# The wait for GpSimd's blanks, behind the idle products ahead of the second attention, and 22 of them in place of 24

### Which function is being tuned?

```python
def reference(x, ...):
    h = _L0_tok_ref(x, L0_tok_w, L0_tok_b)                 # 16 x 179 x 192
    h = h + _L0_attn_ref(_layernorm(h), ...)
    h = h + _L0_ffn_ref(_layernorm(h), ...)                # the first feed-forward
    h = h + _L1_attn_ref(_layernorm(h), ...)               # the second attention
    h = h + _L1_ffn_ref(_layernorm(h), ...)
    return h

# in _L1_attn_ref
def fake_quant_sym8(x):
    scale = jnp.maximum(jnp.max(jnp.abs(x)) / 127.0, 1e-08)    # over all tokens of all images
    q = jnp.clip(jnp.round(x / scale), -128.0, 127.0) * scale
    return x + jax.lax.stop_gradient(q - x)
xq = fake_quant_sym8(x)
Q = (xq @ Wq + bq).reshape(B, N, H, D).transpose(0, 2, 1, 3)
K = (xq @ Wk + bk).reshape(B, N, H, D).transpose(0, 2, 1, 3)
V = (xq @ Wv + bv).reshape(B, N, H, D).transpose(0, 2, 1, 3)
```

### What does the change do?

The wait for `qv_blank` goes from ahead of the first batch of idle products to behind the wait for `x_maxed`, directly ahead of the turn. The first batch has 22 products in place of 24. The other waits and the second batch of 9 stay as they are.

```diff
             pe.wait_ge(w1_ready, 1)
             pe.wait_ge(w1_loaded, 16 * 21)
-            pe.wait_ge(qv_blank, 4)
             pe.wait_ge(small1, 2)
             pe.wait_ge(y_step, B - 1)
-            warm_up(24)
+            warm_up(22)
             pe.wait_ge(f_added, B)
             pe.wait_ge(n3_step, B - 2)
             warm_up(9)
             pe.wait_ge(x_maxed, 1)
+            pe.wait_ge(qv_blank, 4)
             pe.transpose(bank_k0[:, 0:128], x_max[:, 0:1].to_broadcast([128, 128]), ident[:, :]).then_inc(x_alled, 1)
             warm_up(9)
             xq_turn(0)
```

### What does the profiler show before the change?

The page is one execution under the profiler, slowest core; times in us unless marked ns, Lnnn a source line. Parts: engine busy times, 40 slices in busy tenths (PEclk is TensorE's granted clock), DMA queues, the critical chain, the costliest instruction groups (busy, mean ns, idle before and its releaser), DMA issues. The chain is left out here.

```text
span 1279.6 us, 44047 instructions
## 1 busy us (share of the span) xinstructions
PE 1081.3 (85%) x18872; PEld 824.9 (64%) x18875; DVE 1072.5 (84%) x2070; ACT 996.7 (78%) x902; POOL 857.4 (67%) x932
## 2 busy tenths in 40 slices
PE   4967878888788788788878877998999999998796
PEld 3644655666566566566656655997567777776595
DVE  8889999999999999999999998588566777788342
ACT  3489999999999999999999999686345555544242
POOL 3099899898889889888988989676011223334354
PEclk9999999999999999999999999998999999999898
DMA  5799999940000000000000000110000200002451
GB/s 161 237 360 359 358 340 330 335 135 11 11 2 11 10 10 4 11 11 2 12 10 3 11 11 3 50 26 1 2 3 3 69 20 19 19 14 62 133 156 45
DMA packets 78547, 107.84 MB, mean 84 GB/s; under 512 B 6963, under 2 KB 76489, under 8 KB 78356
## 3 DMA queue, kind: packets, MB, share of 16 engines
q1 hardware_dynamic: 67894, 91.62, 21.9%
q0 software_dynamic: 5360, 8.02, 2.0%
q10 hardware_dynamic: 5104, 5.43, 1.5%
HBM read 18.32 MB, written 83.85 MB: 80 GB/s over the span
## 5 line engine op out<-in xcount | busy, mean ns | idle before, releaser
L1031 ACT ACTIVATE work<-work 128x2864 f32<-128x2864 f32 (+1 forms) x272 | 681.3, 2598 | 4.9 <-POOL work L452 4.7
L452 POOL TENSOR_TENSOR work<-shared 128x1253 f32<-128x1253 f32 (+1 forms) x272 | 612.1, 2268 | 79.2 <-PE psum L2074 68.0
L2074 PE MATMUL psum<-work,ws_place 128*32 128x179 f32 x8640 | 395.2, 322 | 138.0 <-ACT work L1031 112.9
L452 DVE TENSOR_TENSOR work<-psum,shared 128x1611 f32<-128x1611 f32 (+3 forms) x288 | 488.0, 1722 | 1.0 <-PE psum L2074 0.4
L2074 PEld LDWEIGHTS psum<-work,ws_place 128*32 128x32 f32 x8640 | 269.3, 111 | 229.6 <-ACT work L1031 174.4
L2279 PE MATMUL psum<-shared 32*32 32x179 f32 (+1 forms) x3456 | 99.1, 326 | 1.2 <-DVE peaks L1682 0.7
L1407 DVE SCALAR_TENSOR_TENSOR p_sb<-psum,bs_col,s_top 128x358 f32<-128x358 f32 x144 | 82.1, 570 | 15.0 <-PE psum L2086 0.2
L920 POOL DMA_INDIRECT xs_dram<-w_store,slot_i x24 | 28.5, 1188 | 81.0 <-DVE slot_i L1782 74.8
L2086 PE MATMUL psum<-ident,p_sb 128*128 128x128 f32 x416 | 77.7, 294 | 1.1 <-ACT pt_region L1017 1.1
L1404 DVE TENSOR_REDUCE s_top<-psum 128x2 f32<-128x358 f32 x144 | 71.5, 496 | 5.5 <-PE psum L2074 5.4
L2086 PEld LDWEIGHTS psum<-ident,p_sb 128*128 128x128 f32 x416 | 43.5, 142 | 42.3 <-issue 33.4
(11 more groups left out here) (445 smaller groups left out, 2023.7 us busy)
## 6 DMA issues: line engine op xcount, KB each, us to landing
xs_dram<-pad_row SPq DMA_DIRECT2D x23, 3088.0 KB, 28.6
pt_region<-xs_dram SPq DMA_DIRECT2D x19, 193.0 KB, 2.4
pt_region<-xs_dram ACTq DMA_DIRECT2D x19, 193.0 KB, 2.8
xs_dram<-pad_row SPq DMA_DIRECT2D x1, 2895.0 KB, 28.4
pt_region<-v_sb SPq DMA_DIRECT2D x22, 96.0 KB
work<-in_x SPq DMA_DIRECT2D x2, 768.0 KB, 9.8
work<-in_x ACTq DMA_DIRECT2D x2, 768.0 KB, 12.5
work<-in_L_ffn_W2T SPq DMA_DIRECT2D x1, 1536.0 KB
```

The lines of the kernel that those rows point to most:

```text
L452: ins = eng.tensor_tensor(dst[:, a * KEEP:e * KEEP].rearrange("p (u s) -> p u s", s=KEEP), k[:, h * KP:h * KP + KEEP].unsqueeze(1).to_broa ...
L1031: act.activation(a, a, ACT.Tanh).then_inc(tanh_done, 1)
L2074: ins = pe.matmul(bank_s[p % 2][32 * quad:32 * quad + 32, at:at + KEEP], ws_place[:, j, :], arg_slot(n)[:, u * KEEP:(u + 1) * KEEP], start ...
```

### How fast was the old version?

| | before |
|---|---|
| median of 3 runs | 1282.94 us (1281.63 to 1284.97) |
| profiled execution | 1281.29 us, its span 1279.6 us |
| TensorE matmul busy | 1081.3 us (85%) |
| VectorE busy | 1072.5 us (84%) |
| ScalarE busy | 996.7 us (78%) |
| GpSimd busy | 857.4 us (67%) |
| mean granted TensorE clock | 0.982 |

### What was predicted before the run?

The prediction took TensorE's idle products, queued behind the wait for GpSimd's blanks and ahead of x_max's turn, as the bound. The turn coming 3.4 us earlier gave 1282.94 - 3.4 = 1279.5 us, range 1277.8 to 1281.6.

### Did it help?

Run time stayed within half a per cent, down by 0.39%.

The changed kernel takes 1277.93 us (median of six runs, 1277.01 to 1280.34) where the kernel before, run beside it, takes 1283.18 us (1281.63 to 1284.97). The ratio is 0.9961 with a 95% interval of 0.9951 to 0.9971, so 3.7 to 6.3 us were gained. The forecast of 1279.5 us had the sign and held the time in its range, 0.13 us above the low end; it gave 3.4 us of gain where 5.2 were measured. Its largest chance, 0.51, went to a change within 0.3%; the measured one is 0.39%.

A forecast was written before the change was run, and what follows sets the result against it.

The forecast's parts named there:

- Its largest chance, 0.51: Whole kernel: time within 0.3% of the kernel before, chance 0.51; faster by over 0.3% had 0.41, slower 0.08.
- what ended last: Ahead of the second attention: TensorE's 33 idle products end last, not VectorE's norms; VectorE idles 4.04 us until near 901.6.
- the moved wait costs nothing: Behind x_max: the wait for GpSimd's blanks has been met for 5 us there and costs nothing.
- the shift is kept: Behind the turn: same chain, then TensorE is the full engine, so nothing swallows the turn's shift of about 3.4 us.
- the clock under the products: Idle products from 889.3 us: with the same clock rise, 31 take about 8.5 us and end at 897.8, level with x_max.
- 33 products took 8.9 us: Idle products before the change: ran from about 892.4 to 901.3 us, first part at clock 0.50, rest at 1.00.
- this floor, 3.6 us: At the turn: if the clock rises sooner, x_max bounds the gain at about 3.6 us.
- The strongest way to slower: Idle products: half clock lasts through all 31, ending near 902.6 us; projections late and at half speed, about 1286 us.

### Why was the prediction right in sign and too small in size?

**The main cause.** Ahead of the turn of x_max, the column of largest absolute values, TensorE ran 33 idle products, which started only when GpSimd's blanks were written, and the turn of x_max stood behind them in TensorE's queue. VectorE waited 4.04 us for it in one profile of the kernel before and 4.86 in another, and 0.41 us after the change (0.41 us is the turn itself). With the change the products start 3 us earlier and are over when x_max comes. In every profile x_max starts 8.04 us after VectorE starts on the last output (8.03 in one); the row maximum that needs the turn comes 12.27 and 13.09 us after that point in the kernel before, and 8.64 with the change: 3.63 to 4.45 us gained.

**Right: what ended last.** The forecast read that idle products, and not the norms on VectorE, held the second attention up. With only the queue made shorter (7 products in place of 24, the wait for the blanks left in its place, the half clock still there) the kernel took 1279.21 us, ratio 0.9974, and the row maximum came after 9.11 us in place of 12.27. That is most of the gain without moving any wait.

**Right: the moved wait costs nothing, and the count hardly matters.** It was said that the blanks are long there when x_max comes: in the changed kernel the last starts at 892.46 and the turn at 898.05. With the wait moved and 24 products the kernel took 1277.7 us with the row maximum after the same 8.64 us; with 22 products and the wait kept the ratio was 1.0002 (0.9993 to 1.0011).

**Right: the shift is kept.** From the row maximum to the last image of the second attention it took 244.2 us before and 244.4 after. So the gain ahead of the row maximum reaches the end of the attention.

**Wrong: the clock under the products.** The sum let the 31 products start at half clock with the same rise as before, 8.5 us in all, level with x_max. In the profile of the changed kernel the clock never fell: the 22 took 4.91 us at a granted clock of 1.00. They were over at 894.4, and so not behind the maximum of image 13 as the forecast had it but 0.6 us ahead of its end (894.53 + 0.51), TensorE waited 0.77 us for it, and later for x_max. With 13 idle products put into the pause of about 3 us in which TensorE waits for the blanks, and the 33 behind the wait left as they were, the clock stayed at 1.00 too, and the 33 took 7.30 us. That kernel took 1280.51 us (ratio 0.9981), its row maximum after 10.31 us: about 2 us for the clock. The two parts, 3.2 us for the shorter queue and 2.0 for the clock, add up to more than the 3.6 of both, since x_max is the floor under both. It is also why the missed clock cost the forecast so little: it had named this floor, 3.6 us. That 31 products on its slow ramp would have ended level with x_max as well is a coincidence of their number.

**What brings the clock down is not settled.** In all five profiles in which TensorE stands still behind the last output product the clock falls, and in the three in which idle products start right there it stays at 1.00. But in the first profile of the kernel before it fell at about 889.2 us (1.00 from 889.0 to 889.2, 0.57 from 889.2 to 889.4), while the last output product was just ending at 889.24. That fall cannot come from the pause behind it; a pause of 2.2 us lay ahead of that product in every profile. So that filling the later pause always keeps the clock at 1.00 is not shown.

By the Trainium skill's page "TensorE: Matmul & The Clock Gate", section "Wait — 56ns, not 53.3ns?", back-to-back products of 512 columns start 426.7 ns apart at the low clock and 215.7 ns apart at the high one. The traces agree. In the changed kernel, at a clock of 1.00, 22 products in 4.91 us, less the last one's own 0.38 us, is 4.53 / 21 = 216 ns; in the kernel before, at 0.50, two weight loads in a row start at 892.78 and 893.21, 0.43 us apart.

**Wrong: one profile stood for the kernel before.** The term "33 products took 8.9 us" was read from a profile in which the clock rose early, 3.7 us after the first product's weights. In a second profile of the same kernel it rose after 5.4 us, the 33 products took 9.92 us, and the row maximum came 0.8 us later. With 22 products and the wait kept it rose after 5.5 us. The kernel before so has a spread in this stretch from run to run, which the profile of the changed kernel, with no half clock there, does not have. Against the two profiles of before the gain in the stretch is 3.6 to 4.5 us, not 3.4.

**Still open.** That leaves 0.8 to 1.6 of the 5.2 us. The measured interval is 3.7 to 6.3 us, so it may be nothing; the kernel with the wait moved and 24 products gained 5.2 us too (five runs). The stretch from the last turn to the end took 132.8 us with the change and 133.8 and 134.9 in the two profiles before, but 133.1 to 134.1 in the five other kernels; no edit touches this part. There too TensorE pauses for 7.3 to 7.7 us and restarts at half clock, but how soon the clock then rises does not order these times: after 2.6 us with the wait moved and 24 products (133.5 us to the end), 3.4 with the change (132.8), 4.3 and 5.0 in the two profiles of the kernel before (134.9 and 133.8) and 5.0 with no products ahead of the turn (133.2). Whether the change makes this part shorter was not settled. The time at which the stretch of the change begins also moves, 889.20 to 892.43 us over eight profiles; it lies ahead of every edit in the program.

**The strongest way to slower** was half clock under all 31 products, about 1286 us. It did not occur. With the wait moved and no products ahead of the turn the clock was at half when x_max came; the row maximum then came after 8.96 us and the first projection 1.2 us later than with the change, and that kernel, at 1280.77 us, was still faster than the one before (ratio 0.9985).

### What carries over to other kernels?

Idle products that keep TensorE's clock up go into its queue like any work: count what stands ahead of the next needed instruction and compare it with when its input is ready; here x_max lay ready for 4 to 5 us. Let such products begin directly behind the last real product and put waits that only later work needs behind them. A wait ahead of them costs twice: the products end later, and here they also ran their first 3.7 to 5.5 us at half clock, which did not occur in any of the three profiles where they began at once. And where a stretch contains a rise of the clock, one profile gives one draw of its length; here two draws of the same kernel differed by 0.8 us.

### What did the runs show of the hardware?

The rise of the granted clock under back-to-back products varied more than expected. Counted from the first idle product's weight load to the rise, it took 3.7 and 5.4 us in the two profiles of the kernel before, 5.5 with 22 products and 4.8 with 7, all with the wait kept. The Trainium skill's page "TensorE: Matmul & The Clock Gate", section "What's actually happening", says that the point varies by ±500 ns with where the first matmul falls; these four span 1.8 us, and here the measurement decides. At the restart near 1195 us, behind the pause of 7.3 to 7.7 us, the rise came 2.6 to 5.7 us after the start of the first product over the eight profiles.

The fall is as loose: around the end of the last output product, ahead of which TensorE had been idle for 2.2 us, the clock fell at once in one profile of the kernel before (granted clock 0.61 from 889 to 890 us, with that product ending at 889.24) and 1.7 us after it in the other (0.88 from 890 to 891, the product ending at 889.09). In the three other profiles with a pause there it took 1.0 to 1.8 us. In the kernel after, gaps of 0.77 us ahead of the second batch and ahead of the turn left it at 1.00.
